# Two-layer transformer: second layer's expert FFN one tile late, summed in PSUM with the attention output

## The chip, the cores and the metric

The kernel is written in Bass for one Trainium2 chip and runs on one of its eight cores. The metric is the device time of one execution in microseconds (us). The kernel before takes 870.18 us, the median of 3 runs (869.54 to 870.62).

Names used below: PE is the matrix engine (TensorE), ACT the scalar engine, DVE the vector engine, POOL the GpSimd engine, SP the engine that issues the DMAs. SBUF is the on-chip working memory, PSUM the accumulator memory of the PE, 8 banks of 128 partitions x 512 floats. Engines have their own instruction streams and meet only at semaphores; `then_inc` raises one, `wait_ge` waits for one.

## The reference, cut to what matters

The input x is (1, 2048, 128). Layer 0 is sliding-window attention plus a ternary FFN; layer 1 is what the change touches. Its attention has 16 heads of size 8, and sums over the keys only the weights, since the einsum's output keeps the query's own v: `opt[l,h,:] = (sum_m att[l,m,h]) * v[l,h,:]`.

```python
xn = _layernorm(x, axis=-1)
x = x + _L1_attn_ref(xn, ...) + _L1_ffn_ref(xn, ...)

# attention of layer 1
att = jnp.einsum('blhd,bmhd->blmh', q, k) * scale
att = jax.nn.softmax(att, axis=2)
opt = jnp.einsum('blmh,blhd->blhd', att, v).reshape(b, l, d)
return opt @ w_out.T + b_out

# FFN of layer 1: one expert of eight, chosen for the whole sequence
h = jax.nn.relu(jnp.einsum('bnh,bhf->bnf', x, w1) + c1[:, None, :])
out = jnp.einsum('bnf,bfh->bnh', h, w2) + c2[:, None, :]
```

## The kernel before, in words

The 2048 rows are T = 16 tiles of 128. The first 290 us compute layer 0, and from its result the normed rows xn1T, v transposed (vT) and the queries and keys of layer 1, split into bf16 parts and written to DRAM scratch (scr_q, scr_k). The rest, on which the change acts, is one pass over the 16 tiles: tile 0 by itself, and tiles 1 to 15 in a hardware loop that PE, ACT, DVE and SP each run on their own (`attend`, `maxima`, the loop at L319). POOL runs `combine` once for each tile.

**Turns.** A tile has 32 score halves (16 heads, 2 halves of the keys, 1024 keys each) and 4 other turns, in one fixed order of 36 turns, numbered 0 to 35 here: A is turn 14, C turn 20, B turn 26, D turn 32 (`OTHERS`), all others are score halves. Turn p uses PSUM banks 2(p mod 4) and the next one: four slots of two banks, so turn p can only begin on PE when turn p - 4 has given its slot back. For a score half PE makes 128 x 1024 scores (2 matmuls, L1215, `score_half`), DVE takes the negated row maximum (L860, `max_half`), and ACT computes exp in place and accumulates the row's sum (L582, `exp_half`); its end frees the slot. In tile 0 the others stand at turns 18, 22, 28 and 32 (A, B, C, D).

**The other turns of tile t, before:**

- A: PE transposes `frep` of tile t - 1, the 128 x 128 factors (`replicate`, L1296), and makes the first half of the hidden layer of tile t (`hidden`, L1308). ACT applies relu (2 activations, L673). DVE multiplies vT by the transposed factors straight from PSUM into optT (`weigh`, L988).
- C: PE makes half of the expert's output (`expert_out`, L1317); DVE adds it to x1 (`add_ffn`, L1005).
- B: PE multiplies optT by w_outT (`attn_out`, L1301) and makes the second half of the hidden layer; relus on ACT; DVE adds the attention output of tile t - 1 to x1 (`finish`, L996) and so raises `o_ready`.
- D: PE makes the other half of the expert's output; DVE adds it (L1005).

The factors come from POOL's `combine` of tile t - 1 (L448 to L461, one exp of it on ACT, L663), in the first third of tile t. `frep` is ready long before turn A.

**Slots of the other turns.** `wait_free` names what frees each: A by its relus and by `opt_ready` (DVE), B by its relus and by `o_ready` (DVE), C and D by `ffn_added` (DVE).

**SP** holds two things in one stream. The queries of a tile sit in one buffer, qst, whose halves (heads 0 to 7, heads 8 to 15) are read from DRAM by two DMAs each (`read_q`, L294); PE waits for them at turns 0 and 8:

```python
with sp_.Fori(1, T) as t:
    sp_.wait_ge(l_scores, t * NC - H1 // 2)
    read_q(t, 0)
    sp_.wait_ge(l_scores, t * NC)
    read_q(t, 1)
    sp_.wait_ge(o_ready, t)
    sp_.dma_start(ov[bass.ds(t - 1, 1)]...).then_inc(stored, 16)
```

In words: heads 0 to 7 of tile t once 24 of the 32 halves of tile t - 1 have been scored, heads 8 to 15 once all are, then the store of tile t - 1 once it is finished, and only then, as SP's stream is in order, the waits and reads for tile t + 1.

Of the kernel before, what the change touches and what calls it, by code (L numbers as in the profile page):

```python
# [52 lines left out]
def two_layers(nc, x, wq, wk, wv, wo, q_norm_w, k_norm_w, ffn_w, ln_gamma, ln_beta,  # L53
# [6 lines left out]
    with ExitStack() as ctx:  # L60
# [71 lines left out]
        qst = sb("qst", [P, H1, P], BF16)  # L132
        fT = sb("fT", [P, 6, NS * H1])
        frep = sb("frep", [P, P])
        lnm = sb("lnm", [P, T, NS * H1])
        lz = sb("lz", [P, T, NS * H1])
        optT = sb("optT", [P, P])
# [48 lines left out]
        gate_step, gate_pe, exp_in, exp2_in = sem("gate_step"), sem("gate_pe"), sem("exp_in"), sem("exp2_in")  # L186
        q_in = [sem("q_in0"), sem("q_in1")]
        l_scores, l_max, l_slots = sem("l_scores"), sem("l_max"), sem("l_slots")
        mn_ready, h_ready = sem("mn_ready"), sem("h_ready")
        biased, ffn_done, ffn_added = sem("biased"), sem("ffn_done"), sem("ffn_added")  # L190
        h_done, comb, comb_e, f_done, opt_ready, o_done, o_ready, stored = (
            sem("h_done"), sem("comb"), sem("comb_e"), sem("f_done"), sem("opt_ready"), sem("o_done"),
# [29 lines left out]
        def _(sp_):  # L222
# [95 lines left out]
            with sp_.Fori(1, T) as t:  # L318

                sp_.wait_ge(l_scores, t * NC - H1 // 2)  # L320
                read_q(t, 0)
                sp_.wait_ge(l_scores, t * NC)
                read_q(t, 1)
                sp_.wait_ge(o_ready, t)
                sp_.dma_start(ov[bass.ds(t - 1, 1)].rearrange("a p d -> p (a d)"),
                              x1[:, bass.ds(t - 1, 1), :].rearrange("p a d -> p (a d)")).then_inc(stored, 16)
            sp_.wait_ge(o_ready, T)
            sp_.dma_start(ov[T - 1], x1[:, T - 1, :]).then_inc(stored, 16)
            sp_.wait_ge(stored, 16 * T)

# [2 lines left out]
        def _(pool):  # L333
# [105 lines left out]
            def combine(t, last=False):  # L439

                m = lnm[:, bass.ds(t, 1), :].rearrange("p a (h s) -> p (a h) s", s=NS)
                z = lz[:, bass.ds(t, 1), :].rearrange("p a (h s) -> p (a h) s", s=NS)
                d, e, w = (fT[:, k, :].rearrange("p (h s) -> p h s", s=NS) for k in range(1, 4))
                n = t * 5

                pool.wait_ge(l_slots, (t + 1) * NC)
                pool.wait_ge(mn_ready, t + 1)
                pool.tensor_tensor(d, fT[:, 0, 0:H1].unsqueeze(2).broadcast_to([P, H1, NS]), m,  # L448
                                   ALU.subtract).then_inc(comb, 1)

                pool.wait_ge(comb_e, t + 1)
                pool.tensor_tensor(w, z, e, ALU.mult).then_inc(comb, 1)
                pool.wait_ge(comb, n + 2)
                pool.tensor_tensor(fT[:, 4, 0:H1], w[:, :, 0], w[:, :, 1], ALU.add).then_inc(comb, 1)
                pool.wait_ge(comb, n + 3)
                if not last:
                    power(fT[:, 5, 0:H1], fT[:, 4, 0:H1], 1, H1).then_inc(comb, 1)
                pool.wait_ge(comb, n + 4)


                pool.tensor_tensor(frep[:].rearrange("p (d h) -> p d h", d=D1),  # L461
                                   fT[:, 4:5, 0:H1].broadcast_to([P, D1, H1]),
                                   fT[:, 5:6, 0:H1].broadcast_to([P, D1, H1]), ALU.mult).then_inc(comb, 1)


            pool.wait_ge(exp2_in, 32)
            pool.tensor_tensor(outb[:, 2, :], outb[:, 0, :], outb[:, 1, :], ALU.add).then_inc(biased, 1)
# [9 lines left out]
        def _(act):  # L477
# [187 lines left out]
            def hidden(t, g):  # L665
# [7 lines left out]
                    last = act.activation(hT[:, f, :], ps[:, b, n * P:(n + 1) * P], ACT.Relu, bias=c1T[:, f:f + 1])  # L673
                last.then_inc(h_ready, 1)

            def attend(t, lagged, turns=TURNS, start=0):
                for p, turn in enumerate(turns):
                    if p < start:
                        continue
                    if isinstance(turn, tuple):  # L680
                        exp_half(t, turn, 2 * (p % BUFS))
                    if lagged and p == 3:
                        combine_exp(t - 1)
                    if turn in ("A", "B"):
                        hidden(t, "AB".index(turn))

            attend(0, False, FIRST_TURNS, EARLY)
            with act.Fori(1, T) as t:
# [5 lines left out]
        def _(dve):  # L694
# [285 lines left out]
                dve.tensor_reduce(fT[:, 0, 0:H1], lnm[:, bass.ds(t, 1), :].rearrange("p a (h s) -> p (a h) s", s=NS),  # L980
                                  AX.X, ALU.min).then_inc(mn_ready, 1)

            def weigh(t):

                dve.wait_ge(f_done, t + 1)
                if later(t):
                    dve.wait_ge(o_done, t)
                dve.tensor_tensor(optT[:], vT[:, tok(t)], ps[:, 2 * (AT["A"] % BUFS) + 1, 0:P], ALU.mult  # L988
                                  ).then_inc(opt_ready, 1)

            def finish(t):

                dve.wait_ge(o_done, t + 1)
                dve.wait_ge(ffn_added, (t + 1) * 2)
                xv = x1[:, bass.ds(t, 1), :].rearrange("p a c -> p (a c)")
                dve.tensor_tensor(xv, xv, ps[:, 2 * (AT["B"] % BUFS) + 1, 0:C], ALU.add).then_inc(o_ready, 1)  # L996

            def add_ffn(t, g):
                dve.wait_ge(ffn_done, t * 2 + g + 1)
                if g:  # L1000
                    dve.wait_ge(ffn_added, t * 2 + 1)
                elif not later(t):
                    dve.wait_ge(biased, 2)
                xv = x1[:, bass.ds(t, 1), :].rearrange("p a c -> p (a c)")
                dve.tensor_tensor(xv, xv, ps[:, 2 * (AT["CD"[g]] % BUFS), 0:C], ALU.add).then_inc(ffn_added, 1)  # L1005

            def maxima(t, lagged, turns=TURNS, start=0):
                for p, turn in enumerate(turns):
                    if p < start:
                        continue  # L1010
                    if isinstance(turn, tuple):
                        max_half(t, turn, 2 * (p % BUFS))
                    if lagged and p == 1:
                        row_maxima(t - 1)
                    if lagged and turn == "A":
                        weigh(t - 1)
                    if lagged and turn == "B":
                        finish(t - 1)
                    if turn in ("C", "D"):
                        add_ffn(t, "CD".index(turn))  # L1020

            maxima(0, False, FIRST_TURNS, EARLY)
            with dve.Fori(1, T) as t:
# [1 line left out]
            row_maxima(T - 1)  # L1025
            dve.wait_ge(comb, (T - 1) * 5 + 3)
            dve.reciprocal(fT[:, 5, 0:H1], fT[:, 4, 0:H1]).then_inc(comb, 1)
            weigh(T - 1)
            finish(T - 1)


        @block.tensor
        def _(pe):
# [261 lines left out]
                pe.wait_ge(comb, t * 5 + 5)  # L1295
                pe.transpose(ps[:, 2 * (AT["A"] % BUFS) + 1, 0:P], frep[:], ident[:]).then_inc(f_done, 1)  # L1296

            def attn_out(t):

                pe.wait_ge(opt_ready, t + 1)  # L1300
                pe.matmul(ps[:, 2 * (AT["B"] % BUFS) + 1, 0:C], optT[:], w_outT[:], start=True, stop=True  # L1301
                          ).then_inc(o_done, 1)

            def hidden(t, g):

                for n in range(2):
                    f = 2 * g + n
                    last = pe.matmul(ps[:, 2 * (AT["AB"[g]] % BUFS), n * P:(n + 1) * P], w1e[:, f:FF:FC],  # L1308
                                     xn1T[:, tok(t)], start=True, stop=True)
                last.then_inc(h_done, 1)  # L1310

            def expert_out(t, g):

                pe.wait_ge(h_ready, t * 2 + g + 1)
                for n in range(2):
                    f = 2 * g + n
                    last = pe.matmul(ps[:, 2 * (AT["CD"[g]] % BUFS), 0:C], hT[:, f, :], w2e[:, f, :],  # L1317
                                     start=(n == 0), stop=(n == 1))
                last.then_inc(ffn_done, 1)

            def wait_free(p, t, first, lagged, turns):

                q, s, lg = p - BUFS, t, lagged
                if first and q < EARLY:
                    if p % BUFS < 2:
                        pe.wait_ge(l_slots, EARLY - 1 + p % BUFS)
                    else:

                        pe.wait_ge(pTa_copied, 2 * T)
                        pe.wait_ge(pTd_copied, 2 * T)  # L1330
                        pe.wait_ge(gate_step, 2)
                        pe.wait_ge(rem_ready, T)
                    return
                if q < 0:
                    q, s, lg = q + len(TURNS), t - 1, True
                user = turns[q]
                if isinstance(user, tuple):
                    pe.wait_ge(l_slots, s * NC + (HALVES.index(user) + 1))
                elif user in "CD":
                    pe.wait_ge(ffn_added, s * 2 + (1 + "CD".index(user)))  # L1340
                else:
                    pe.wait_ge(h_ready, s * 2 + (1 + "AB".index(user)))
                    if lg:
                        pe.wait_ge(opt_ready if user == "A" else o_ready, s)

            def attend(t, first, lagged, turns=TURNS):
                for p, turn in enumerate(turns):
# [15 lines left out]
                        pe.wait_ge(exp2_in, 32)  # L1363
                    if turn == "A" and lagged:
                        replicate(t - 1)
                    if turn == "B" and lagged:
                        attn_out(t - 1)
                    if turn in ("A", "B"):
                        hidden(t, "AB".index(turn))
                    if turn in ("C", "D"):  # L1370
                        expert_out(t, "CD".index(turn))

            attend(0, True, False, FIRST_TURNS)
            with pe.Fori(1, T) as t:
# [1 line left out]

            pe.wait_ge(l_slots, T * NC)
            replicate(T - 1)
            attn_out(T - 1)


_INS = ["L0_attn_x", "L0_attn_wq", "L0_attn_wk", "L0_attn_wv", "L0_attn_wo", "L0_attn_q_norm_w", "L0_attn_k_norm_w",
# [39 lines left out]
```

## Time and profile before

| | before |
|---|---|
| median of 3 runs | 870.18 us (869.54 to 870.62) |
| the profiled execution: its own time, its span | 871.28 us, 869.5 us |
| DVE busy | 816.6 us (94%) |
| ACT busy | 790.0 us (91%) |
| PE busy (matmuls) | 618.4 us (71%) |
| POOL busy | 185.5 us (21%) |
| granted PE clock, mean | 0.644 |
| DMA moved | 19.84 MB, 23 GB/s on average |

The span runs from the first to the last instruction of the core; the rest of the execution's time lies around it. An engine is busy while one of its instructions runs; two in a row can overlap by some 0.1 us in the records, so the distance from start to start is what an instruction costs its engine. Bracketed times in the timeline are an engine's idle time ahead of a group, with what ended it. The end of a matmul is modelled, its start is not.

### The profile page before, as it was taken

The page shows a single profiled execution, that of the slowest core. Times are in us where ns is not written, and L with a number is a line of the kernel's source. Part 1 is how long each engine was busy: PE and PEld are TensorE (multiplying, and loading weights), DVE is VectorE, ACT ScalarE, POOL GpSimd, SP SyncE. Part 2 cuts the span into 40 slices and gives each one's busy share as a digit, 9 for nine tenths or more (in the row PEclk, how much of TensorE's full clock was granted, in tenths as well). Part 3 has the DMA queues.
Part 4 walks back from the last instruction along what each step waited for, and adds up shares of the span by engine and source line. Part 5 has one row for each costly group of instructions (what it writes and reads, how often), then busy time and mean ns, then how long its engine had stood idle before and what let it go on. Part 6 is the DMA issues. An engine that isn't in the chain of part 4 may idle for free.

```text
span 869.5 us, 13631 instructions
## 1 busy us (share of the span) xinstructions
PE 618.4 (71%) x3257; PEld 316.3 (36%) x3257; DVE 816.6 (94%) x1163; ACT 790.0 (91%) x1868; POOL 185.5 (21%) x242
## 2 busy tenths in 40 slices
PE   5679999999976666667666576666667666675764
PEld 4668877877853221212112121211212122121211
DVE  6769998998987999999999999999999999999996
ACT  3777877877877999999999999999999999999997
POOL 4425445445431211010101101011010101101010
PEclk9989999999995555555555555555555555555555
DMA  6000022041524100000000000000000000000000
GB/s 176 2 1 13 17 49 43 14 64 27 57 38 86 24 1 21 12 9 21 0 21 0 21 12 9 21 0 21 9 12 12 9 21 0 21 12 9 21 0 6
DMA packets 58996, 19.84 MB, mean 23 GB/s; under 512 B 48988, under 2 KB 58593, under 8 KB 58849
## 3 DMA queue, kind: packets, MB, share of 16 engines
q1 hardware_dynamic: 58976, 19.62, 11.1%
q8 instruction: 8, 0.13, 0.1%
q14 instruction: 12, 0.09, 0.0%
HBM read 13.84 MB, written 5.77 MB: 23 GB/s over the span
## 4 chain that ended last, share of the span: by engine, by line
ACT 44%; issue 30%; PE 12%; DVE 10%; SPq 1%; POOL 1%; DMA 1%; ACTq 1%; DVEq 0%; POOLq 0%
ACT ps L582 29%; ACT sp L564 9%; DVE lnm L860 6%; PE ps L1215 2%; PE ps L1193 2%; PE ps L1175 2%; PE ps L1163 2%; ACT xkT L673 2%; ACT pTs L479 1%; PE ps L1208 1%; DVE yTs L732 1%; PE ps L1144 1%; ACT vs L479 1%; DVE st L704 1%; ACT parts L646 1%
## 5 line engine op out<-in xcount | busy, mean ns | idle before, releaser
L860 DVE TENSOR_REDUCE lnm<-ps 128x1024 f32 (+1 forms) x512 | 586.8, 1212 | 6.0 <-PE ps L1215 5.2
L582 ACT ACTIVATE ps<-ps,lnm 128x1024 f32<-128x1024 f32 x512 | 557.7, 1092 | 5.7 <-DVE lnm L860 1.9
L1215 PE MATMUL ps<-kst,qst 48*128 48x512 bf16 x1024 | 303.2, 602 | 175.2 <-ACT ps L582 170.0
L1215 PEld LDWEIGHTS ps<-kst,qst 48*128 48x128 bf16 x1024 | 52.2, 101 | 406.1 <-ACT ps L582 376.5
L582 ACT ACTIVATION_READ_ACCUMULATOR ps<-ps,lnm (+1 forms) x512 | 102.4, 200 | 0.0
L448 POOL TENSOR_TENSOR fT<-fT,lnm 128x32 f32<-128x32 f32 x16 | 3.9, 246 | 458.3 <-ACT ps L582 458.3
L564 ACT ACTIVATE sp<-sp,z 128x128 f32<-128x128 f32 x256 | 99.0, 394 | 1.7 <-DVE z L839 1.5
L414 POOL TENSOR_TENSOR sp<-sp,z 128x512 f32<-128x512 f32 x64 | 65.3, 1041 | 120.0 <-DVE z L848 120.0
L1317 PE MATMUL ps<-xkT 128*128 128x128 f32 x128 | 39.1, 461 | 15.6 <-ACT ps L582 15.6
L564 ACT ACTIVATION_READ_ACCUMULATOR sp<-sp,z 128x1 f32 x256 | 49.6, 194 | 0.0
L350 POOL TENSOR_TENSOR fT<-fT,cst 128x16 f32<-128x16 f32 x15 | 43.6, 2908 | 1.2
L823 DVE TENSOR_TENSOR sp<-ps,biasm 128x512 f32<-128x512 f32 x64 | 41.0, 682 | 1.7 <-PE ps L1163 1.3
L1193 PE MATMUL ps<-pTs,vs 128*64 128x256 f32 x256 | 34.7, 390 | 10.4 <-ACT pTs L479 10.4
L1317 PEld LDWEIGHTS ps<-xkT 128*128 128x128 f32 x128 | 29.7, 322 | 31.7 <-ACT ps L582 31.2
L839 DVE TENSOR_REDUCE z<-sp 128x8 f32<-128x1024 f32 x32 | 38.7, 1209 | 0.1
L1163 PE MATMUL ps<-ks,qs 64*128 64x128 f32 x512 | 37.7, 288 | 0.7 <-DVE ks L894 0.2
L1308 PE MATMUL ps<-xn1T,xkT 128*128 (+1 forms) x128 | 37.2, 446 | 0.3 <-DMA c1T<-in_L_ffn_b 0.3
L1175 PE MATMUL ps<-ident,sp 128*128 128x128 f32 x256 | 35.9, 283 | 0.1
L1208 PE MATMUL ps<-woT,yTs 128*128 128x128 f32 x256 | 34.3, 292 | 1.9 <-DVE rem L966 1.8
L1208 PEld LDWEIGHTS ps<-woT,yTs 128*128 128x128 f32 x256 | 33.6, 207 | 3.9 <-issue 3.2
L1144 PE MATMUL ps<-xqf,wqT 128*128 (+1 forms) x256 | 33.0, 282 | 2.3 <-DVE yTs L732 1.6
L1163 PEld LDWEIGHTS ps<-ks,qs 64*128 64x128 f32 x512 | 31.9, 191 | 6.3 <-issue 6.3
(161 smaller groups left out, 657.9 us busy)
## 6 DMA issues: line engine op xcount, KB each, us to landing
qst<-scr_q SPq DMA_DIRECT2D x64, 96.0 KB, 2.4
scr_k<-parts SPq DMA_DIRECT2D x16, 96.0 KB, 1.9
scr_q<-parts SPq DMA_DIRECT2D x16, 96.0 KB, 2.0
kst<-scr_k SPq DMA_DIRECT2D x3, 384.0 KB
xs<-in_L_attn_x SPq DMA_DIRECT2D x4, 256.0 KB, 3.3
biasm<-in_alibi SPq DMA_DIRECT2D x1, 1024.0 KB, 5.4
scr_q<-parts SPq DMA_DIRECT2D x16, 64.0 KB, 1.8
out<-x SPq DMA_DIRECT2D x16, 64.0 KB, 1.6
```

Of the source, the lines that this page charges most:

```text
L350: return pool.tensor_tensor(o, i, cst[:, col:col + 1].broadcast_to([P, n]), ALU.pow)
L414: pool.tensor_tensor(sp[:, u, hs, :], sp[:, u, hs, :], z0[:, u, 2, hs].unsqueeze(2).broadcast_to([P, 4, P]), ALU.mult).then_inc(probs_read ...
L564: last = act.activation(sp[:, u, s, :], sp[:, u, s, :], ACT.Exp, bias=z0[:, u, 0, s:s + 1], accum_out=z0[:, u, 1, s:s + 1])
L582: act.activation(bank(b, 2), bank(b, 2), ACT.Exp, bias=col(lnm), accum_out=col(lz)).then_inc(l_slots, 1)
L860: dve.tensor_reduce(lnm[:, bass.ds(t, 1), i:i + 1].rearrange("p a b -> p (a b)"), bank(b, 2), AX.X, ALU.max, negate=True).then_inc(l_max, 1)
L1144: last = pe.matmul(qv[:, j // 4, j % 4 // 2, j % 2], wqT[:, j, :], xqT[:, tok(t)], start=True, stop=True)
L1163: last = pe.matmul(ps[:, 2 * h + r, (2 * b + a) * P:(2 * b + a + 1) * P], qs[rr, u, 4 * h + 2 * a + b, :], ks[rr, u, h, b, :], start=True, ...
L1175: last = pe.transpose(ps[:, 4 + r, s * P:(s + 1) * P], sp[:, u, 8 * h + 4 * r + s, :], ident[:])
L1193: last = pe.matmul(ps[r * HD:(r + 1) * HD, 6, b * 256:(b + 1) * 256], vs[:, u, b, g * HD:(g + 1) * HD], pTs[:, h, 4 * r + 2 * b:4 * r + 2 ...
L1208: pe.matmul(ps[:, 7, 0:C], yTs[:, u, j, :], woT[:, j, :], start=(j == 0), stop=False)
L1215: last = pe.matmul(ps[:, b + n, :], qst[rows, h, :], kst[rows, c, h, :], start=True, stop=True)
L1317: last = pe.matmul(ps[:, 2 * (AT["CD"[g]] % BUFS), 0:C], hT[:, f, :], w2e[:, f, :], start=(n == 0), stop=(n == 1))
```

## The change

The hidden layer and expert output of tile t - 1, not tile t, are made during tile t (in tile 0, those of tile 15), so FFN and attention output of one tile meet. Attention output is multiplied after the second expert matmul pair, in turn D, and accumulated into the same PSUM bank; DVE adds the sum once. ACT copies the transposed factors from PSUM to SBUF (fTs) after its relus of turn A, and POOL multiplies them with vT at the end of `combine`. `weigh` and `finish` stay on DVE for the last tile alone. `o_ready` is now raised in every turn D, tile 0's included, so SP waits for one more.

```diff
             sp_.wait_ge(l_scores, t * NC)
             read_q(t, 1)
-            sp_.wait_ge(o_ready, t)
+            sp_.wait_ge(o_ready, t + 1)
...
+                if not last:
+                    pool.wait_ge(f_copied, t + 1)
+                    pool.tensor_tensor(optT[:], vT[:, tok(t)], fTs[:], ALU.mult).then_inc(opt_ready, 1)
...
+            def copy_f(t):
+                act.wait_ge(f_done, t + 1)
+                copy(fTs[:], ps[:, 2 * (AT["A"] % BUFS) + 1, 0:P], f_copied)
...
                         hidden(t, "AB".index(turn))
+                    if turn == "A" and lagged:
+                        copy_f(t - 1)
...
+            def add_rest(t, e, lagged):
+                dve.wait_ge(ffn_added, t + 1)
+                dve.wait_ge(ffn_done, t * 2 + 2)
+                if lagged:
                     dve.wait_ge(o_done, t)
...
+                dve.tensor_tensor(xv, xv, ps[:, 2 * (AT["D"] % BUFS), 0:C], ALU.add).then_inc(o_ready, 1)
...
-                    if lagged and turn == "A":
-                        weigh(t - 1)
-                    if lagged and turn == "B":
-                        finish(t - 1)
-                    if turn in ("C", "D"):
-                        add_ffn(t, "CD".index(turn))
+                    if turn == "C":
+                        add_half(t, t - 1 if lagged else T - 1)
+                    if turn == "D":
+                        add_rest(t, t - 1 if lagged else T - 1, lagged)
...
-            def attn_out(t):
+            def attn_out(t, alone=False):
                 pe.wait_ge(opt_ready, t + 1)
-                pe.matmul(ps[:, 2 * (AT["B"] % BUFS) + 1, 0:C], optT[:], w_outT[:], start=True, stop=True
+                pe.matmul(ps[:, 2 * (AT["D"] % BUFS), 0:C], optT[:], w_outT[:], start=alone, stop=True
                           ).then_inc(o_done, 1)
...
                 elif user in "CD":
-                    pe.wait_ge(ffn_added, s * 2 + (1 + "CD".index(user)))
+                    pe.wait_ge(ffn_added if user == "C" else o_ready, s + 1)
                 else:
                     pe.wait_ge(h_ready, s * 2 + (1 + "AB".index(user)))
-                    if lg:
-                        pe.wait_ge(opt_ready if user == "A" else o_ready, s)
+                    if lg and user == "A":
+                        pe.wait_ge(f_copied, s)
...
-                    if turn == "B" and lagged:
+                    if turn in ("A", "B"):
+                        hidden(t - 1 if lagged else T - 1, "AB".index(turn))
+                    if turn in ("C", "D"):
+                        expert_out(t, "CD".index(turn), lagged)
+                    if turn == "D" and lagged:
                         attn_out(t - 1)
```

How PE's stream in the loop changes, from turn 25 (a score half) on. Before, turn B and, six turns on, turn D:

```order
L1215 MATMUL ps<-kst,qst 128x512 x2
L1338 REGISTER_ALU
L1301 MATMUL ps<-w_outT,optT 128x128
L1308 MATMUL ps<-xn1T,xkT 128x128 x2
L1338 REGISTER_ALU
L1215 MATMUL ps<-kst,qst 128x512 x2
...
L1317 MATMUL ps<-xkT 128x128 x2
L1338 REGISTER_ALU
L1215 MATMUL ps<-kst,qst 128x512 x2
```

In the changed kernel, the same two places (all its lines stand 15 lower in the file here):

```order
L1230 MATMUL ps<-kst,qst 128x512 x2
L1353 REGISTER_ALU
L1323 MATMUL ps<-xn1T,xkT 128x128 x2
L1353 REGISTER_ALU
L1230 MATMUL ps<-kst,qst 128x512 x2
...
L1332 MATMUL ps<-xkT 128x128 x2
L1316 MATMUL ps<-w_outT,optT 128x128
L1353 REGISTER_ALU
L1230 MATMUL ps<-kst,qst 128x512 x2
```

The attention output's matmul (w_outT by optT) has left turn B and stands behind the expert matmuls of turn D, ahead of the score half of turn 33.

POOL's stream at the end of `combine`, changed kernel:

```order
L459 REGISTER_ALU
L462 TENSOR_TENSOR frep<-fT 128x128
L468 ISA
L468 TENSOR_TENSOR optT<-vT,fTs 128x128
L475 REGISTER_ALU
```

The last TENSOR_TENSOR is new; it stood on DVE, in turn A.

## Rows read from the trace of the kernel before

**Rows 1.** Windows: length, busy PE, PEld, DVE, ACT, POOL, then clock, DMA share, GB/s.
```profile
453.00:490.50 37.50, 24.43 (x83) 7.70 (x83) 37.28 (x38) 37.26 (x70) 4.07 (x5) 0.50 0.05 12
```
**Rows 2.** Timeline of DVE, one tile: start us, us, engine, line, operation, count.
```profile
601.87 13.65 DVE L860 TENSOR_REDUCE lnm<-ps 128x1024 f32 x12
615.45 0.27 DVE L988 TENSOR_TENSOR optT<-vT,ps 128x128 f32<-128x128 f32 x1
615.75 5.75 DVE L860 TENSOR_REDUCE lnm<-ps 128x1024 f32 x5
621.42 0.28 DVE L1005 TENSOR_TENSOR x<-x,ps 128x128 f32 x1
621.61 5.74 DVE L860 TENSOR_REDUCE lnm<-ps 128x1024 f32 x5
627.27 0.27 DVE L996 TENSOR_TENSOR x<-x,ps 128x128 f32 x1
627.73 5.75 DVE L860 TENSOR_REDUCE lnm<-ps 128x1024 f32 x5 [0.19 <-PE ps L1215]
633.40 0.27 DVE L1005 TENSOR_TENSOR x<-x,ps 128x128 f32 x1
633.60 5.74 DVE L860 TENSOR_REDUCE lnm<-ps 128x1024 f32 x5
639.35 1.21 DVE L860 TENSOR_REDUCE lnm<-ps 128x1024 f32 x1
```
**Rows 3.** Timeline of PE in the same tile, around turns A, C, B and D.
```profile
615.00 0.61 PE L1215 MATMUL ps<-kst,qst 48*128 48x512 bf16 x2
619.63 1.22 PE L1317 MATMUL ps<-xkT 128*128 128x128 f32 x4 [0.49 <-ACT ps L582]
620.79 0.61 PE L1215 MATMUL ps<-kst,qst 48*128 48x512 bf16 x2
625.35 0.80 PE L1301 MATMUL ps<-w_outT,optT 128*128 128x128 f32 x2 [0.52 <-ACT ps L582]
626.99 1.23 PE L1215 MATMUL ps<-kst,qst 48*128 48x512 bf16 x4
631.48 1.23 PE L1317 MATMUL ps<-xkT 128*128 128x128 f32 x4 [0.52 <-ACT ps L582]
632.64 0.61 PE L1215 MATMUL ps<-kst,qst 48*128 48x512 bf16 x2
```
**Rows 4.** Timeline of ACT: exps of turns 15, 16, 22, 25, 27, 28, and the relus.
```profile
616.77 0.62 ACT L673 ACTIVATE xkT<-ps,c1T 128x128 f32<-128x128 f32 x2
617.27 1.09 ACT L582 ACTIVATE ps<-ps,lnm 128x1024 f32<-128x1024 f32 x1
618.36 1.10 ACT L582 ACTIVATE ps<-ps,lnm 128x1024 f32<-128x1024 f32 x1
...
624.09 1.09 ACT L582 ACTIVATE ps<-ps,lnm 128x1024 f32<-128x1024 f32 x1
...
627.48 1.09 ACT L582 ACTIVATE ps<-ps,lnm 128x1024 f32<-128x1024 f32 x1
628.59 0.62 ACT L673 ACTIVATE xkT<-ps,c1T 128x128 f32<-128x128 f32 x2
629.10 1.09 ACT L582 ACTIVATE ps<-ps,lnm 128x1024 f32<-128x1024 f32 x1
630.23 1.09 ACT L582 ACTIVATE ps<-ps,lnm 128x1024 f32<-128x1024 f32 x1
```
**Rows 5.** Groups by line, ACT: a 128x128 copy out of PSUM.
```profile
L627 ACT ACTIVATE xn1T<-ps 128x128 f32 x12 | 3.3, 278 | 10.4 <-PE ps L1266 10.4
```
**Rows 6.** SP's DMA issues around turn B, and the query reads' landing times.
```profile
627.75 0.37 SPq L325 DMA_DIRECT2D out<-x  x1
628.64 0.83 SPq L294 DMA_DIRECT2D qst<-scr_q  x2
...
DMA to landing us min/median/max: 2.2/2.3/2.5
```

More of the change, by code:

```diff
@@ L134, in two_layers @@
         frep = sb("frep", [P, P])
+        fTs = sb("fTs", [P, P])
         lnm = sb("lnm", [P, T, NS * H1])
@@ L188, in two_layers @@
         l_scores, l_max, l_slots = sem("l_scores"), sem("l_max"), sem("l_slots")
-        mn_ready, h_ready = sem("mn_ready"), sem("h_ready")
+        mn_ready, h_ready, f_copied = sem("mn_ready"), sem("h_ready"), sem("f_copied")
         biased, ffn_done, ffn_added = sem("biased"), sem("ffn_done"), sem("ffn_added")
@@ L323, in _ @@
                 read_q(t, 1)
-                sp_.wait_ge(o_ready, t)
+                sp_.wait_ge(o_ready, t + 1)
                 sp_.dma_start(ov[bass.ds(t - 1, 1)].rearrange("a p d -> p (a d)"),
                               x1[:, bass.ds(t - 1, 1), :].rearrange("p a d -> p (a d)")).then_inc(stored, 16)
-            sp_.wait_ge(o_ready, T)
+            sp_.wait_ge(o_ready, T + 1)
             sp_.dma_start(ov[T - 1], x1[:, T - 1, :]).then_inc(stored, 16)
@@ L981, in row_maxima @@
                                   AX.X, ALU.min).then_inc(mn_ready, 1)
-            def weigh(t):
-                dve.wait_ge(f_done, t + 1)
-                if later(t):
-                    dve.wait_ge(o_done, t)
[L988 to L1005, printed above, removed]
+            def weigh_last():
+                dve.wait_ge(f_done, T)
+                dve.wait_ge(o_done, T - 1)
+                dve.tensor_tensor(optT[:], vT[:, tok(T - 1)], ps[:, 2 * (AT["A"] % BUFS) + 1, 0:P], ALU.mult
+                                  ).then_inc(opt_ready, 1)
@@ new lines, in finish_last, with add_half @@
+            def finish_last():
+                dve.wait_ge(o_done, T)
+                dve.tensor_tensor(x1[:, T - 1, :], x1[:, T - 1, :], ps[:, 2 * (AT["D"] % BUFS), 0:C],
+                                  ALU.add).then_inc(o_ready, 1)
+            def add_half(t, e):
+                dve.wait_ge(ffn_done, t * 2 + 1)
+                if not later(t):
+                    dve.wait_ge(biased, 2)
+                xv = x1[:, bass.ds(e, 1), :].rearrange("p a c -> p (a c)")
+                dve.tensor_tensor(xv, xv, ps[:, 2 * (AT["C"] % BUFS), 0:C], ALU.add).then_inc(ffn_added, 1)
@@ L1007, in maxima @@
+            def add_rest(t, e, lagged):
+                dve.wait_ge(ffn_added, t + 1)
+                dve.wait_ge(ffn_done, t * 2 + 2)
+                if lagged:
+                    dve.wait_ge(o_done, t)
+                xv = x1[:, bass.ds(e, 1), :].rearrange("p a c -> p (a c)")
+                dve.tensor_tensor(xv, xv, ps[:, 2 * (AT["D"] % BUFS), 0:C], ALU.add).then_inc(o_ready, 1)
             def maxima(t, lagged, turns=TURNS, start=0):
@@ L1027, in _ @@
             dve.reciprocal(fT[:, 5, 0:H1], fT[:, 4, 0:H1]).then_inc(comb, 1)
-            weigh(T - 1)
-            finish(T - 1)
+            weigh_last()
+            finish_last()
         @block.tensor
@@ L1296, in replicate, with hidden @@
                 pe.transpose(ps[:, 2 * (AT["A"] % BUFS) + 1, 0:P], frep[:], ident[:]).then_inc(f_done, 1)
-            def attn_out(t):
+            def attn_out(t, alone=False):
                 pe.wait_ge(opt_ready, t + 1)
-                pe.matmul(ps[:, 2 * (AT["B"] % BUFS) + 1, 0:C], optT[:], w_outT[:], start=True, stop=True
+                pe.matmul(ps[:, 2 * (AT["D"] % BUFS), 0:C], optT[:], w_outT[:], start=alone, stop=True
                           ).then_inc(o_done, 1)
-            def hidden(t, g):
+            def hidden(e, g):
                 for n in range(2):
@@ L1308, in hidden, with expert_out @@
                     last = pe.matmul(ps[:, 2 * (AT["AB"[g]] % BUFS), n * P:(n + 1) * P], w1e[:, f:FF:FC],
-                                     xn1T[:, tok(t)], start=True, stop=True)
+                                     xn1T[:, tok(e)], start=True, stop=True)
                 last.then_inc(h_done, 1)
-            def expert_out(t, g):
+            def expert_out(t, g, lagged):
                 pe.wait_ge(h_ready, t * 2 + g + 1)
@@ L1317, in expert_out @@
                     last = pe.matmul(ps[:, 2 * (AT["CD"[g]] % BUFS), 0:C], hT[:, f, :], w2e[:, f, :],
-                                     start=(n == 0), stop=(n == 1))
+                                     start=(n == 0), stop=(n == 1 and not (g and lagged)))
                 last.then_inc(ffn_done, 1)
@@ L1365, in attend @@
                         replicate(t - 1)
-                    if turn == "B" and lagged:
+                    if turn in ("A", "B"):
[3 more added lines that the diff above has]
+                    if turn == "D" and lagged:
                         attn_out(t - 1)
[L1368 to L1371, printed above, removed]
             attend(0, True, False, FIRST_TURNS)
@@ L1378, in _ @@
             replicate(T - 1)
-            attn_out(T - 1)
+            attn_out(T - 1, True)
 _INS = ["L0_attn_x", "L0_attn_wq", "L0_attn_wk", "L0_attn_wv", "L0_attn_wo", "L0_attn_q_norm_w", "L0_attn_k_norm_w",
```

## The prediction

> **What bounds the kernel now.** I first read the windows for the loop over tiles. In 37.5 us DVE is busy for 37.28 and ACT for 37.26, PE for 24.43, POOL for 4.07, at a granted PE clock of 0.50, so 1.2 GHz [rows 1]. Two engines look full, so busy time can't say which of them sets the pace. The timelines can. The first reduce of turn 2 starts at 601.87 and that of the next tile at 639.35: a tile takes 37.48 us [rows 2]. DVE's runs of reduces go at 1.13 us from start to start (12 from 601.87 to 615.45, 5 from 615.75 to 621.42), and nearly nothing stands between them [rows 2]. ACT can start an exp every 1.09 us when it lags (617.27 to 618.36, behind the relus) [rows 4]. In the quiet stretches it starts each exp 1.35 us after DVE's reduce of the same turn: reduce 25 at 621.61 + 4 x 1.13 = 626.13, its exp at 627.48 [rows 2, 4]. So DVE leads, ACT follows, and ACT has slack: 32 x 1.09 = 34.9, two relu pairs at 0.50 each, some 0.1 for the small exp, 36.0 of 37.48. PE never fills up, but it stands inside a loop of its own: a turn's PSUM slot is that of four turns earlier.
>
> **The slot loop, in numbers.** After an exp starts, PE starts the turn that uses its slot 1.25 us later (exp 28 at 630.23, turn D at 631.48; exp 22 at 624.09, turn B at 625.35) [rows 3, 4]. The turn's own work then passes before PE can score the next half: 1.16 us in C and D (619.63 to 620.79, 631.48 to 632.64) and 1.64 us in B (625.35 to 626.99), which has the attention output's matmul on top [rows 3]. A score half takes 0.61, and DVE starts its reduce 0.13 after that (626.99 + 0.61 to 627.73) [rows 2, 3].
>
> **Part 1, the two operations that leave DVE.** Both stand in front of a reduce that has to wait for PE anyway.
>
> - Turn A, the multiply at 615.45. The scores of turn 15 start at 615.00, so its reduce can't start before 615.00 + 0.61 + 0.13 = 615.74; it starts at 615.75 [rows 2, 3]. PE's turn A is unchanged. Taking the multiply away gives 0.
> - Turn B, the add at 627.27. Next reduce 627.73, again PE's time (627.60 + 0.13) [rows 2, 3]. Here PE gets shorter by the attention matmul, 1.64 - 1.16 = 0.48, so DVE can go on at 627.27: a gain of 0.46. That gain is needed below.
>
> **Part 2, the copy on ACT**, after the relus of turn A. Its price: a 128 x 128 copy out of PSUM lasts 0.28 [rows 5]; two relus cost 0.50 from the first's start to the next exp (616.77 to 617.27), so 0.25 each, and the pair lasts 0.62 = 0.25 + 0.37 [rows 4]. A relu lasts 0.37 and costs 0.25, so neighbours overlap by 0.12, and the copy costs between 0.28 - 0.12 = 0.16 and 0.25; I take 0.20. Upper end 0.36, if it waits a little as well. Exp 15 moves from 617.27 to 617.47, exp 16 to 618.56. PE's turn C waits for that one (1.27 from 618.36 to 619.63 now): 618.56 + 1.27 = 619.83, scores of turn 21 at 620.99, reduce at 621.73. It started at 621.61, so DVE loses 0.12 (0.08 to 0.27 at the ends). The page "ScalarE: Activation LUTs" of the Trainium skill, section "What ACT_TABLE_LOAD costs", prices an activation with immediate scale and bias at 186 + 0.833 N ns with 93 ns of overlap, an estimate of 0.20 for N = 128; no row here shows that copy alone.
>
> **Part 3, turn D.** DVE's reduces 21 to 25 start from 621.73, and 27 can start at 621.73 + 5.66 = 627.39 (PE is ready at 627.37). Exp 25 starts at 626.26 + 1.35 = 627.61. The relus of turn B follow, and exp 27 comes 1.62 after exp 25 (627.48 to 629.10), at 629.23, exp 28 at 630.32 [rows 4]. Before, the relus were hidden because DVE was late too; now ACT is behind, and B's gain ends in ACT's lag. PE's turn D starts at 630.32 + 1.25 = 631.57 and now holds 6 matmul passes where it held 4. The nearest row is turn B as it was, 6 passes in 1.64 us: scores of turn 33 at 633.21, reduce at 633.95. Before it was 633.60 [rows 2]. **A tile is 0.35 us longer** up to here, in spite of two operations less on DVE. Ends: 0.30 to 0.55.
>
> **Part 4, SP's queue.** This is the largest term. Behind the wait for `o_ready` SP holds the store and the first query read of the next tile. Before, `o_ready` rose with the add in turn B (627.27 + 0.27 = 627.54). The store went out at 627.75, 0.21 later, the two reads at 628.64 and 0.83 - 0.37 = 0.46 after it, and each lands 2.2 to 2.5 us after its issue: all there at 631.4 [rows 2, 6]. PE needs them at turn 0 of the next tile, 36 here, whose reduce starts at 633.60 + 3 x 1.13 = 636.99, thus its scores by 636.25. There were 4.8 us to spare. After, `o_ready` rises with the add of turn D. The attention matmul ends as the scores of turn 33 begin, 633.28; DVE, idle since turn 31, adds from 633.35 to 633.62. The store goes at 633.83, the reads at 634.72 and 635.18, the second lands at 637.48. With an estimated 0.1 for PE to notice (no row shows it; 0 to 0.2, as DVE needs 0.13 after PE), scores at 637.58, reduce of turn 36 at 638.32. Without this wait it would be 633.95 + 3.39 = 637.34. **Another 0.98 us for each tile that has a successor**, all of it idle time of PE, DVE and ACT. The second pair of reads (turn 8) goes out after the first and has some 9 us, so it costs nothing. The store's own later time costs nothing in the loop, since nobody reads it.
>
> **Other edits.** POOL's multiply reads a copy finished near 617.8 and must be done by 632.7; POOL is busy for 4.07 of 37.5 us, so it is hidden; were it later than that, turn D would wait for it one to one. Two `x1` adds remain, as before at C (0.19 net) and inside D's wait. The tail after the loop (last transpose, multiply, matmul, add, store) is the same. Tile 0 has the same work in the same turns; it only makes another tile's FFN.
>
> **The sum.** Tiles 1 to 15 each lose 0.35: 15 x 0.35 = 5.2. Tiles 1 to 14 each have a late query read behind them: 14 x 0.98 = 13.7. Together 18.9 or 19 us. The profiled execution took 871.28, which gives 890.3; it stands 1.1 above the median of 870.18, so for the median I say 889.2. For the bounds of the terms: landing 2.2 or 2.5 instead of 2.3 (-1.4, +2.8), PE's reaction (-1.4, +1.4), copy (-0.6, +2), turn D (-0.5, +1.3). They give 885 to 896.
>
> **The rivals.** About 0.2% (1.7 us) is what a measurement of this kernel can tell from no change.
>
> 1. *Faster: DVE is full, and what leaves it is won.* For it: 37.28 of 37.5 us busy, and the two operations take 0.30 (615.45 to 615.75) and 0.46 (627.27 to 627.73) on DVE [rows 1, 2]. That would be 15 x 0.76 = 11.4 us, 858.8. It decides if PE's waits in turns A and B follow DVE's pace and not ACT's, and if query reads are early enough. Against it: the starts after both operations agree with PE's to 0.01 us, and a read issued in D comes too late by the rows. Chance 0.07. The Trainium skill's page "Perfetto Trace Analysis", section "Optimizing Scalar/DVE Operations", says that with a saturated DVE it may pay to move work to ScalarE or GpSimd; by that rule this rival is the forecast. The trace agrees that DVE is saturated.
> 2. *Slower, but only by the slot loop.* If the query read lands by 636.6, for instance because its wait doesn't stand behind the store's, only part 3 is left: 15 x 0.35 = 5.2, 875.4. Against it is SP's single stream: the read stood 0.89 behind the store. The wait must move by less than some 5 us for this; it moves by 6.1. Chance 0.07.
> 3. *No change.* ACT catches up between turns B and D, D's longer matmuls cost what B's lost, and the read is hidden: 870. It needs two of my steps wrong. Chance 0.03.
>
> That the change doesn't do what it says is unlikely: PE's and POOL's streams show the moved instructions.
>
> **How the numbers follow.** My case has 0.83, of which 885 to 896 takes most. The rivals lie below it, so I stretch the range to 882, where a read that is late by only half falls; about 8 in 10 lie inside. Faster 0.07, same 0.03, slower 0.90.
>
> **What would show each step.** In the profile after: a tile of 38.8 us instead of 37.48; each tile but the last with one wait of PE on a query DMA of qst, ahead of turn 0, and a DVE gap of about 1 us there; DVE busy about 36.7 us in a tile; query reads issued about 1 us after turn D's add, 14 times; the reduce of turn 33 6.6 us after that of turn 27, where it is 5.9 now; reduce 15 still 0.3 after reduce 13's end, with idle in place of the multiply. The forecast is wrong if PE never waits for qst, if DVE's gap at turn A is gone, or if a tile is under 37.9 us.

## The result and the profile after

The changed kernel takes 892.72 us, the median of 4 runs (891.92 to 893.3), beside 869.86 us (869.53 to 870.62) for the kernel before, here the median of 4: a ratio of 1.0258, 95% interval 1.0246 to 1.027. It is slower by about 22.5 us. The profiled executions are 892.83 and 871.28 us, spans 891.0 and 869.5, so 21.5 us are to be found.

The windows of the kernel after, one tile's worth in each (columns as in [rows 1]):

```profile
453.00:492.00 39.00, 24.00 (x83) 7.78 (x83) 37.22 (x36) 37.33 (x71) 4.51 (x6) 0.50 0.05 12
492.00:531.00 39.00, 23.99 (x83) 7.77 (x83) 37.31 (x36) 37.42 (x71) 4.51 (x6) 0.50 0.05 12
```

A tile's worth is now 39.00 us with 36 instructions on DVE where it was 37.50 with 38, and DVE stands still for 1.7 to 1.8 us of it. The granted PE clock is 0.50 in both, so 1.2 GHz. DVE's timeline over one tile, from the reduce of turn 2 to that of the next tile (columns as in [rows 2]):

```profile
614.21 13.65 DVE L871 TENSOR_REDUCE lnm<-ps 128x1024 f32 x12
628.07 5.75 DVE L871 TENSOR_REDUCE lnm<-ps 128x1024 f32 x5 [0.20 <-PE ps L1230]
633.73 0.27 DVE L1013 TENSOR_TENSOR x<-x,ps 128x128 f32 x1
634.03 11.47 DVE L871 TENSOR_REDUCE lnm<-ps 128x1024 f32 x10
645.64 0.29 DVE L1022 TENSOR_TENSOR x<-x,ps 128x128 f32 x1
646.21 3.49 DVE L871 TENSOR_REDUCE lnm<-ps 128x1024 f32 x3 [0.28 <-PE ps L1230]
650.82 2.35 DVE L871 TENSOR_REDUCE lnm<-ps 128x1024 f32 x2 [1.13 <-PE ps L1230]
653.09 0.17 DVE L991 TENSOR_REDUCE fT<-lnm 128x16 f32 x1
653.19 13.65 DVE L871 TENSOR_REDUCE lnm<-ps 128x1024 f32 x12
```

653.19 - 614.21 = 38.98 us a tile, 1.50 more than before. The fourteen tiles of the loop that have a successor take 38.87 to 39.16, 39.01 on average; before, all took 37.47 or 37.48. Held against [rows 2], stretch by stretch:

| from reduce to reduce | before | after | difference |
|---|---|---|---|
| turn 2 to 15 (over A) | 13.88 | 13.86 | -0.02 |
| turn 15 to 21 (over C) | 5.86 | 5.96 | +0.10 |
| turn 21 to 33 (over B, D) | 11.99 | 12.18 | +0.19 |
| turn 33 to turn 2 of the next tile | 5.75 | 6.98 | +1.23 |

In the last stretch DVE stands idle for 1.13 us ahead of turn 0. Who it waits for is on PE's timeline (turn D, the scores of 33 and 34, turn 35, then 0), and who PE waits for is on SP's:

```profile
644.89 0.64 PE L1316 MATMUL ps<-w_outT,optT 128*128 128x128 f32 x2
645.46 1.22 PE L1230 MATMUL ps<-kst,qst 48*128 48x512 bf16 x4
647.16 0.61 PE L1230 MATMUL ps<-kst,qst 48*128 48x512 bf16 x2 [0.49 <-ACT ps L586]
650.07 1.89 PE L1230 MATMUL ps<-kst,qst 48*128 48x512 bf16 x8 [2.30 <-DMA qst<-scr_q]
```
```profile
646.13 0.37 SPq L326 DMA_DIRECT2D out<-x  x1
647.02 1.86 SPq L295 DMA_DIRECT2D qst<-scr_q  x4
```

PE is idle for 2.30 us for the query DMA. The store leaves SP 0.20 after DVE's add in turn D has ended (645.64 + 0.29), the query reads 0.89 behind it, and all four follow each other, where before two went out after turn B [rows 6] and two at the tile's end. The first line is the kernel before, with the same four reads spread over 7.84 us; the second is from the waits of the changed kernel, 14 of them, one for each tile that has a successor:

```profile
628.64 7.84 SPq L294 DMA_DIRECT2D qst<-scr_q  x4
```
```profile
PE ps L1230 <- DMA qst<-scr_q: 32.7, 14, 2.5
```

Two readings here mislead. DVE's busy time in a tile hardly fell, 37.28 to 37.22 or 37.31, though two operations of 0.27 each left and I had expected 36.7. A reduce is recorded with 1.21 us and the next one starts 1.13 behind it, so two records in a row overlap by some 0.08, and behind a wait they don't: about five overlaps fewer give 0.4 of the 0.54 back. And the chain that ended last puts only 4% of the span on the qst DMA.

### The profile page after: what moved, and what is told of

Same layout as the page of the kernel before. It is cut to its first block, busy times and chain, and to the rows that moved or that the text cites. A ratio compares the mean times of both kernels' runs of the same rounds, so it can differ in the third digit from the quotient of the medians.

```text
span 891.0 us, 13585 instructions
## 1 busy us (share of the span) xinstructions
PE 610.2 (68%) x3257; PEld 315.1 (35%) x3257; DVE 815.3 (91%) x1133; ACT 790.8 (89%) x1883; POOL 191.9 (22%) x257
## 4 chain that ended last, share of the span: by engine, by line
ACT 47%; issue 24%; PE 13%; DVE 7%; DMA 5%; SPq 2%; POOL 1%; ACTq 1%; DVEq 0%; POOLq 0%
ACT ps L586 31%; ACT sp L568 9%; DMA qst<-scr_q 4%; DVE lnm L871 3%; PE ps L1332 2%; PE ps L1208 2%; ACT xkT L677 2%; PE ps L1178 2%; PE ps L1190 2%; PE ps L1230 1%; ACT pTs L483 1%; PE ps L1316 1%; PE ps L1159 1%; DVE yTs L743 1%; SPq L326 1%
## 5 line engine op out<-in xcount | busy, mean ns | idle before, releaser
L1230 PE MATMUL ps<-kst,qst 48*128 48x512 bf16 x1024 | 297.5, 605 | 203.8 <-ACT ps L586 165.6
L586 ACT ACTIVATION_READ_ACCUMULATOR ps<-ps,lnm (+1 forms) x512 | 106.0, 207 | 0.0
L1323 PE MATMUL ps<-xn1T,xkT 128*128 (+1 forms) x128 | 39.6, 464 | 8.1 <-ACT ps L586 7.8
L1323 PEld LDWEIGHTS ps<-xn1T,xkT 128*128 128x128 f32 x128 | 32.3, 324 | 17.0 <-ACT ps L586 16.5
```

What stands on the lines that cost most here:

```text
L586: act.activation(bank(b, 2), bank(b, 2), ACT.Exp, bias=col(lnm), accum_out=col(lz)).then_inc(l_slots, 1)
L1230: last = pe.matmul(ps[:, b + n, :], qst[rows, h, :], kst[rows, c, h, :], start=True, stop=True)
```

## The experiments

Each kernel's time is beside that of the kernel before on the same chip. "Tile" is read from DVE's timeline, as above.

**1. The query read ahead of the store's wait.** In the changed kernel, SP's loop becomes (tile 1's reads ahead of it and the store of tile T - 2 behind it are left out here):

```diff
+            with sp_.Fori(2, T) as t:
+                sp_.wait_ge(l_scores, t * NC - H1 // 2)
+                read_q(t, 0)
+                sp_.wait_ge(o_ready, t)
+                sp_.dma_start(ov[bass.ds(t - 2, 1)]...).then_inc(stored, 16)
+                sp_.wait_ge(l_scores, t * NC)
+                read_q(t, 1)
```

> The changed kernel with SP's two jobs in another order: the read of heads 0 to 7 of the next tile stands ahead of the wait for o_ready and the store, which now writes the tile one iteration later. My theory: the late query read is 14 x 1.21 = 17.0 us of the loss; without it a tile takes 37.77 us (0.29 over before: 0.10 behind turn C, 0.19 behind turn D), so 874.3 us, and PE no longer waits for qst. Rival (slot loop alone): PE's gap ahead of turn 0 comes from the freed slot of turn D (o_ready), not from the read; then the time stays at 892 to 893.

875.35 us against 870.65, ratio 1.0054 (1.0039 to 1.007). DVE's timeline:

```profile
604.01 13.66 DVE L877 TENSOR_REDUCE lnm<-ps 128x1024 f32 x12
617.87 5.75 DVE L877 TENSOR_REDUCE lnm<-ps 128x1024 f32 x5 [0.20 <-PE ps L1236]
623.54 0.28 DVE L1019 TENSOR_TENSOR x<-x,ps 128x128 f32 x1
623.85 11.48 DVE L877 TENSOR_REDUCE lnm<-ps 128x1024 f32 x10
635.45 0.29 DVE L1028 TENSOR_TENSOR x<-x,ps 128x128 f32 x1
636.02 5.75 DVE L877 TENSOR_REDUCE lnm<-ps 128x1024 f32 x5 [0.28 <-PE ps L1236]
641.69 0.18 DVE L997 TENSOR_REDUCE fT<-lnm 128x16 f32 x1
641.78 13.66 DVE L877 TENSOR_REDUCE lnm<-ps 128x1024 f32 x12
```

The tile is 37.77 us, as expected, and the 1.13 of idle are gone; turns 33 to 37 are one run of five reduces again. Some 17 of the 22 us were the late read. The 0.28 ahead of turn 33 is still there: it has another cause.

**2. The late wait alone, in the kernel before.**

```diff
                 sp_.wait_ge(o_ready, t)
+                sp_.wait_ge(ffn_added, (t + 1) * 2)
                 sp_.dma_start(ov[bass.ds(t - 1, 1)]...
```

> The kernel before with one wait more on SP: the store of a tile waits for the add in turn D of the next tile as well, everything else untouched. My theory: the wait's place alone costs the time. Add ends 633.67, reads 1.10 and 1.56 us later, 2.6 us to land as the second pair follows at once, 0.75 to the reduce: turn 36 at 638.58 where it is 636.99, so 14 x 1.59 = 22 us, 892 us. Rival (it takes the changed PE and ACT turns as well): the queue hides most of it, 870 to 878.

892.82 us against 870.65, ratio 1.0258 (1.0242 to 1.0274): the whole size of the change's loss, from one wait on an engine that computes nothing. The gap stands at the same place:

```profile
612.28 2.36 DVE L861 TENSOR_REDUCE lnm<-ps 128x1024 f32 x2 [1.41 <-PE ps L1216]
```

So a late read is enough. A tile takes 39.07 us on average (38.94 to 39.32), so the read costs this kernel 1.60 a tile, where 1.59 was expected. That the two kernels agree to 0.1 us is chance, as the changed one loses 1.26 to the read on average and 0.29 elsewhere, and this one 1.60 to the read alone.

**3. The second pair of reads later.** In the changed kernel:

```diff
                 sp_.wait_ge(l_scores, t * NC)
+                sp_.wait_ge(q_in[0], (t + 1) * 32)
                 read_q(t, 1)
```

> The changed kernel; SP sends the read of heads 8 to 15 only when the one of heads 0 to 7 has landed. My theory: reads land in 2.6 us after the change, not 2.3, because the second pair follows at once in the same queue; alone they take 2.3 again and each of 14 tiles gets 0.25 shorter: 889.2 us. Rival (the store ahead of the reads, or the DRAM, makes them slow): 892.7, landing stays at 2.6.

890.19 us against 870.65, ratio 1.0228 (1.0212 to 1.0244); the tiles take 38.84 on average, 0.17 less than in the changed kernel, where 0.25 was expected. The second read is issued 0.41 behind the first in both kernels. From there to PE's first scores it takes 2.43 us here (644.21 to 646.64) and 2.64 in the changed kernel (647.43 to 650.07); the medians over the tiles are 2.47 and 2.66. The rows of the issues and PE's wait, in this kernel:

```profile
643.80 3.78 SPq L295 DMA_DIRECT2D qst<-scr_q  x4
```
```profile
646.64 1.89 PE L1231 MATMUL ps<-kst,qst 48*128 48x512 bf16 x8 [2.09 <-DMA qst<-scr_q]
```

The pages' median from issue to landing, over all query reads, is 2.6 us in the changed kernel and 2.4 in this one, as in the kernel before:

```profile
qst<-scr_q SPq DMA_DIRECT2D x64, 96.0 KB, 2.6
```
```profile
qst<-scr_q SPq DMA_DIRECT2D x64, 96.0 KB, 2.4
```

With two more reads issued right behind it, the second read of a pair landed 0.2 us later. The first one did not: its median is 2.4 in both.

**4. The attention matmul out of turn D's way.** On top of 1:

```diff
-                    if turn == "D" and lagged:
+                    if lagged and p == AT["D"] + 1:
                         attn_out(t - 1)
...
-                    if turn == "D":
+                    if (p == AT["D"] + 1) if lagged else turn == "D":
                         add_rest(t, t - 1 if lagged else T - 1, lagged)
```

> As e1_read_first, and the attention output's matmul stands behind the score half of turn 33, DVE's add behind the reduce of turn 33, so turn D holds 4 matmul passes again. My theory: the two passes more in turn D hold up reduce 33 by 0.42; DVE's add costs 0.19 in its new place, so a tile is 0.24 shorter than in e1: 870.7 us, and DVE's gap ahead of reduce 33 shrinks from 0.57 to about 0.3. Rival (DVE's wait and add in turn D are the cost, not PE's passes): no shorter than e1, 874 us.

871.47 us against 870.65, ratio 1.001 (1.0001 to 1.0019); tile 37.53, 0.24 under 1. DVE's rows around turn 33:

```profile
620.58 11.47 DVE L877 TENSOR_REDUCE lnm<-ps 128x1024 f32 x10
632.32 1.23 DVE L877 TENSOR_REDUCE lnm<-ps 128x1024 f32 x1 [0.27 <-PE ps L1236]
633.46 0.28 DVE L1028 TENSOR_TENSOR x<-x,ps 128x128 f32 x1
633.66 4.61 DVE L877 TENSOR_REDUCE lnm<-ps 128x1024 f32 x4
```

Turn 33's reduce comes 11.74 after turn 21's, where it was 12.17 in experiment 1. That is the two passes' 0.43. The add then costs 0.21 behind it (632.32 + 1.13 to 633.66).

**5. The multiply back on DVE.** On top of 1, `weigh` in turn A as before, no copy, nothing on POOL.

```diff
-                    if turn == "A" and lagged:
-                        copy_f(t - 1)
...
+                    if lagged and turn == "A":
+                        weigh(t - 1)
```

> As e1_read_first, but DVE multiplies in turn A as before; ACT's copy and POOL's multiply are gone. My theory: the multiply hides in DVE's wait for the scores of turn 15 and costs nothing, and without the copy reduce 21 starts 0.10 sooner: a tile of 37.67 us, 3 us over before, 1.5 under e1. Rival (DVE is full, each of its operations costs its 0.19 to 0.30): 3 to 4.5 us more than e1.

873.12 us against 870.49, ratio 1.0027 (1.0015 to 1.0038); tile 37.64, 0.13 under 1. An operation more on the busiest engine, and a shorter tile.

**6. The copy alone, in the kernel before.** ACT's copy and POOL's multiply in, DVE's multiply out, nothing else.

> The kernel before with one part of the change alone: ACT copies the transposed factors, POOL multiplies, DVE's multiply in turn A is gone; FFN, attention output and store as before. My theory: nothing is won in turn A (idle in place of the multiply), the copy costs 0.10 behind turn C: 15 x 0.10 = 1.5 us more than before. Rival (DVE is full): 15 x 0.19 to 0.30 = 3 to 4.5 us less than before.

872.0 us against 870.49, ratio 1.002 (1.0011 to 1.0029); 1.5 us slower, as the theory had it. The tile is 37.57, and DVE's rows over turn A show idle time in place of the multiply of [rows 2]:

```profile
601.90 13.65 DVE L870 TENSOR_REDUCE lnm<-ps 128x1024 f32 x12
615.75 5.75 DVE L870 TENSOR_REDUCE lnm<-ps 128x1024 f32 x5 [0.20 <-PE ps L1223]
621.42 0.27 DVE L1015 TENSOR_TENSOR x<-x,ps 128x128 f32 x1
621.73 5.75 DVE L870 TENSOR_REDUCE lnm<-ps 128x1024 f32 x5
```

**7. All of PE's extra work spread.** On top of 4, the second matmul of each of the turns A, B, C, D stands behind the next score half, the transpose behind the one after, C's add behind a reduce.

```diff
+                    if lagged:
+                        for g in (0, 1):
+                            for n in (0, 1):
+                                if p == AT["AB"[g]] + n:
+                                    hidden(t - 1, g, (n,))
+                                if p == AT["CD"[g]] + n:
+                                    expert_out(t, g, lagged, (n,))
+                    if lagged and p == AT["A"] + 2:
+                        replicate(t - 1)
```

> As e4_attn_behind_33, and the matmuls of turns A, B, C and D are spread: one pair of passes in the turn itself, the second behind the next score half, the transpose behind the one after; DVE's adds one reduce later. My theory: with 0.58 instead of 1.16 to 1.39 between freed slot and next scores DVE never waits, and then its own work is the tile: 32 x 1.133 + 0.09 + 2 x 0.19 = 36.7 us, 0.8 less than before: 15 x 0.8 = 12 us faster, about 859. Rival (ACT's lag, not PE's passes, sets the tile): at best ACT's 36.15 leaves no more than half of that, 865 or more.

877.28 us against 870.49, ratio 1.0083 (1.0069 to 1.0096). The expectation failed by 18 us, and on the wrong side. PE's rows around turn C, and ACT's exps of turns 16 and 17:

```profile
622.38 0.80 PE L1340 MATMUL ps<-xkT 128*128 128x128 f32 x2 [0.49 <-ACT ps L592]
623.48 0.61 PE L1236 MATMUL ps<-kst,qst 48*128 48x512 bf16 x2 [0.30 <-ACT ps L592]
624.01 0.79 PE L1340 MATMUL ps<-xkT 128*128 128x128 f32 x2
624.74 0.61 PE L1236 MATMUL ps<-kst,qst 48*128 48x512 bf16 x2
```
```profile
621.10 1.11 ACT L592 ACTIVATE ps<-ps,lnm 128x1024 f32<-128x1024 f32 x1
622.19 1.12 ACT L592 ACTIVATE ps<-ps,lnm 128x1024 f32<-128x1024 f32 x1
```

With half the work in turn C, PE still starts the scores of turn 21 only 1.10 us after the turn's start: those scores go into the slot of turn 17, whose exp starts at 622.19, plus 1.25 is 623.44. I had only counted turn C's own slot, that of turn 16. As exps come 1.09 apart behind the relus, I estimate that up to about 1.1 us of work in such a turn is free, and 1.16 costs 0.06. So taking work out of the turn wins next to nothing. What is put behind the score half is free only while it fits. Behind turn 21 it fits: the scores of turn 22 start some 0.2 late, at 624.74, but their reduce starts at 625.56, behind DVE's add. Behind turn 33 it doesn't, as the second pair and the attention matmul both stand there. The exp of turn 30, PE, and DVE's reduce of turn 34:

```profile
635.17 1.11 ACT L592 ACTIVATE ps<-ps,lnm 128x1024 f32<-128x1024 f32 x1
```
```profile
635.36 0.61 PE L1236 MATMUL ps<-kst,qst 48*128 48x512 bf16 x2 [0.30 <-ACT ps L592]
635.90 0.79 PE L1340 MATMUL ps<-xkT 128*128 128x128 f32 x2
636.48 0.64 PE L1322 MATMUL ps<-w_outT,optT 128*128 128x128 f32 x2
637.05 2.28 PE L1236 MATMUL ps<-kst,qst 48*128 48x512 bf16 x8
```
```profile
637.79 4.62 DVE L877 TENSOR_REDUCE lnm<-ps 128x1024 f32 x4 [0.28 <-PE ps L1236]
```

The slot of turn 30 would let turn 34 begin at 635.17 + 1.25 = 636.42; it begins at 637.05. From reduce 33 to reduce 34 it is 1.69 us, where it is 1.34 in experiment 4. That is 0.35 of the 0.44 that this tile (37.97) is longer.

**8. The same spreading in the kernel before.** The matmuls split as in 7, DVE's four operations behind reduces 16, 27, 21 and 33.

> The kernel before with the same spreading of PE's matmuls, and DVE's operations behind the reduces 16, 27, 21 and 33: four of them a tile, not two, the FFN not late, no copy. My theory: DVE's work is the tile here too, 32 x 1.133 + 0.09 + 4 x 0.19 = 37.1 us, so 15 x 0.38 = 5.7 us faster than before, 864.5, and 5.7 slower than e6: what the change was after is worth 0.38 a tile once PE's turns are no gate. Rival (the change brings nothing even then): e6 and e9 within 1 us.

873.62 us against 870.49, ratio 1.0033 (1.0024 to 1.0043). Failed like 7: slower, not 6 us faster. It is 3.7 us faster than 7, where 5.7 slower was expected, so saving two operations on DVE is no gain here either, as far as the two can be compared: 7 also has the copy, and its attention matmul behind turn 33. The tile is 37.65 us. Against the kernel before, 0.14 is won up to the reduce of turn 21, 0.11 is lost from there to turn 33, and 0.20 is lost between the reduces of 33 and 34, where the add of turn D now stands.

**9. The sum in PSUM, without the copy.** Experiments 4 and 5 together.

> e4_attn_behind_33 with e5's multiply: query read first, attention matmul behind the score half of turn 33, multiply on DVE in turn A, no copy; what stays of the change is the FFN one tile late and the sum in PSUM. My theory: 37.53 of e4 less 0.10 to 0.13 for the copy, 37.42 a tile: 0.5 to 1 us under the kernel before and 1.5 to 2 under e4. Rival (copy and turn D's passes overlap, both cannot be won): no less than e4, 871.5.

869.26 us against 869.9, ratio 0.9991 (0.9982 to 1.0); tile 37.42. As forecast, though the interval touches 1: at best level with the kernel before.

**10. The kernel before, with only the attention output moved.**

```diff
-                    if turn == "B" and lagged:
+                    if lagged and p == AT["B"] + 1:
                         attn_out(t - 1)
...
-                    if lagged and turn == "B":
+                    if lagged and p == AT["B"] + 1:
                         finish(t - 1)
```

> The kernel before; only the attention matmul moves from turn B behind the score half of turn 27, and DVE's add behind the reduce of turn 27. My theory: reduce 27 starts 0.46 sooner, the add takes 0.19 of it behind, and turn D takes some back as reduce 33 cannot start before PE's 633.38 (now 633.60), since ACT's relus of turn B are fixed to exp 25: 0.22 a tile, 3.3 us less than before, 867.2. Rival (ACT's relus and the slot of turn 28 take all of it back): no change.

866.51 us against 869.9, ratio 0.9965 (0.9952 to 0.9979): the fastest of all, with all four operations still on DVE. Its rows for turns 21 to 33:

```profile
618.42 6.95 DVE L860 TENSOR_REDUCE lnm<-ps 128x1024 f32 x6
625.28 0.28 DVE L996 TENSOR_TENSOR x<-x,ps 128x128 f32 x1
625.48 4.61 DVE L860 TENSOR_REDUCE lnm<-ps 128x1024 f32 x4
630.00 0.28 DVE L1005 TENSOR_TENSOR x<-x,ps 128x128 f32 x1
630.20 5.74 DVE L860 TENSOR_REDUCE lnm<-ps 128x1024 f32 x5
```

From turn 21 to 33 it is 11.78 us, 0.21 less than before [rows 2], expected 0.22; 15 times that is 3.2.

## Why the prediction held, and where it was off

By its own steps:

- **What bounds the kernel.** PE's scores set DVE's restart after turns A and B. Confirmed for A by experiment 6 (the multiply gone, no gain) and 5 (the multiply back, no loss): the stretch from turn 2 to 15 takes 13.85 us in both, 13.88 in the kernel before. For B it is confirmed by experiment 10.
- **Part 1, turn B.** The ten reduces of turns 21 to 31 run through, so the 0.46 was won there, and turn D took it back, as said.
- **Part 2, the copy.** I took 0.20 for it and 0.12 for its effect. It costs ACT 0.15, and C's stretch grew by 0.10; experiments 5 and 6, which each trade it against the multiply, put it at 0.13 and 0.09 a tile. ACT's rows in the kernel after show the price, 629.61 to 629.76:

```profile
629.61 0.28 ACT L483 ACTIVATE fTs<-ps 128x128 f32<-128x128 f32 x1
629.76 1.10 ACT L586 ACTIVATE ps<-ps,lnm 128x1024 f32<-128x1024 f32 x1
```

- **Part 3, turn D.** 0.35 said for C and D together, 0.29 measured (0.10 + 0.19); the six passes took 1.58 us (643.88 to 645.46), not 1.64. Experiment 4 moves the last two of them away and gets 0.43 back ahead of turn 33.
- **Part 4, the query read.** The mechanism is right, its size was off: 0.98 said, 1.22 measured between reduces 33 and 36 in the tile shown (4.61 for 3.39), and 1.26 on average over the fourteen tiles. The term is the landing. I took 0.46 from the first read's issue to the second's, 2.3 to its landing and 0.1 for PE's reaction; in the tile shown it was 0.41, 2.59 and 0.05, by the trace's records. So two parts were too high by 0.05 each, which is luck, and the landing was too low by 0.3. Some 0.1 of that has nothing to do with the change: my 2.3 was the median of first and second reads together, and the second of a pair takes 2.4 before too. The other 0.2 is the burst. I had written that the second pair "costs nothing"; as SP is late, both pairs now go out together, and experiment 3 shows what that costs. The step at fault is that one: a wait that is moved also moves what follows it closer together.
- **The sum.** 15 x 0.29 + 14 x 1.22 = 21.4 of the 21.5 us between the spans, or 22.0 with the average of 1.26. I had 19.0, thus 889.2 where 892.72 came; it lies in the range. Two errors partly cancel in it: C and D were 0.06 a tile too dear, the read 0.24 to 0.28 too cheap.
- **The rivals.** The faster one, that DVE is full and each operation costs its time, has fallen with experiments 5, 6 and 10. "Slower by the slot loop alone" describes the changed kernel once the read is early: experiment 1, 4.7 us over before, where 5.2 was given. It doesn't describe the change itself.

The Trainium skill's page "Perfetto Trace Analysis", section "Optimizing Scalar/DVE Operations", says that moving work off a saturated DVE to ScalarE or GpSimd may make sense. DVE was busy for 99% of the loop here, and by experiment 6 the move of the multiply lost 1.5 us. The same page's section "Optimization Strategy" says that a gap which repeats on the engine that should be full can mean too little SBUF or PSUM for the next tile. The gaps of 0.20 ahead of turn 15 and of 0.28 ahead of turn 33 do come in each tile, behind a turn whose PSUM slot is not a score half's. That more slots would close them is not shown, as no run had more.

What stays open: no run isolates which of the four moved operations of experiment 8 lost how much; the stretches show only where in the tile it was lost. And how much of the second read's later landing comes from each of the two reads behind it was not separated.

## What to carry to other kernels

An operation on a busy engine is only worth removing if the instruction behind it is not waiting for something else; hold its end against the time at which its successor's input is ready, and expect nothing if they agree to a few hundredths. When a signal is raised later, go down the whole stream of each engine that waits for it, DMA queues above all: the costly thing may be an unrelated prefetch that stands behind the wait. With a ring of PSUM slots, ask for each turn which earlier turn frees its slot, also for the turn after the one that is edited: that tells which work is free, and moving work there can win (experiment 10) while moving more of it loses (experiment 7).

## What the runs showed of the hardware that I had not expected

Two 96 KB query reads took 2.43 us from the second's issue to PE's first matmul when nothing followed them, and 2.64 when two more were issued at once behind. PE's matmul started 0.05 us after the landing in both. A 128 x 128 float copy from PSUM by ACT, recorded with 0.28 us, cost its engine 0.15 between a relu and an exp, where a relu with a bias from SBUF costs 0.25.
